# The order of GpSimd's work in the routed stage of a one-core mixture-of-experts decoder: scatter-adds between the two halves of a tile's low parts

**Trace summary.** The page is one execution under the profiler, slowest core; times in us unless marked ns, Lnnn a source line. Parts: engine busy times, 40 slices in busy tenths (PEclk is TensorE's granted clock), DMA queues, the critical chain, the costliest instruction groups (busy, mean ns, idle before and its releaser), DMA issues. The chain is left out here.

```text
span 1152.4 us, 32258 instructions
## 1 busy us (share of the span) xinstructions
PE 1055.9 (92%) x12782; PEld 988.2 (86%) x12782; DVE 837.6 (73%) x1396; ACT 617.5 (54%) x1266; POOL 530.3 (46%) x519
## 2 busy tenths in 40 slices
PE   3789999999999999999975999999999899998992
PEld 2678889989889989899865999998998899998992
DVE  1577787778777877778645744578798789888756
ACT  1245456555556555566544333466666567565636
POOL 4153333344334344344211477356556666456644
PEclk9899999999999999999986999999999999999997
DMA  7585455445554444441215432467877778886548
GB/s 208 100 190 107 82 102 115 115 105 104 123 103 103 107 94 82 94 67 38 94 38 167 146 108 102 136 203 212 262 228 218 219 229 255 228 243 190 146 82 236
DMA packets 292244, 166.49 MB, mean 144 GB/s; under 512 B 219712, under 2 KB 263232, under 8 KB 291264
## 3 DMA queue, kind: packets, MB, share of 16 engines
q1 hardware_dynamic: 276640, 140.77, 44.6%
q0 software_dynamic: 13872, 21.18, 9.2%
q10 hardware_dynamic: 1584, 2.49, 0.6%
HBM read 121.46 MB, written 52.30 MB: 151 GB/s over the span
## 5 line engine op out<-in xcount | busy, mean ns | idle before, releaser
L1763 POOL DMA_INDIRECT total_scratch<-kept_late,slot_meta x71 | 129.6, 1826 | 130.8 <-DMA slot_meta<-slots_scratch 66.1
L1595 DVE TENSOR_TENSOR prod<-kept_weights,up 128x512 f32<-128x512 f32 (+1 forms) x112 | 71.9, 642 | 87.0 <-PE up L1266 46.6
L1753 POOL TENSOR_TENSOR act_lo<-prod,act_hi 128x512 fp32r<-128x512 f32 x62 | 101.9, 1822 | 32.6 <-ACT act_hi L1366 32.6
L684 ACT ACTIVATE p3t<-psum 128x512 f32<-128x512 f32 x128 | 68.8, 596 | 88.5 <-PE psum L533 88.5
L1366 ACT ACTIVATE act_hi<-prod 128x512 fp32r<-128x512 f32 x94 | 59.3, 631 | 88.7 <-DVE prod L1595 88.5
L1342 ACT ACTIVATE we_hi<-w_raw 128x1024 fp32r<-128x1024 f32 x81 | 85.5, 1056 | 14.8 <-PE down L1288 14.8
L1359 ACT ACTIVATE kept_weights<-gate 128x512 f32<-128x512 f32 (+1 forms) x112 | 62.6, 559 | 52.2 <-PE gate L1266 44.7
L855 DVE TENSOR_REDUCE max<-psum 128x16 f32<-128x2048 f32 x32 | 73.3, 2292 | 18.2 <-PE psum L519 18.2
L935 POOL TENSOR_TENSOR ctx_lo<-ctx_t,ctx_hi 128x512 fp32r<-128x512 f32 x16 | 20.6, 1288 | 141.0 <-ACT ctx_hi L594 141.0
L374 PE MATMUL psum<-kept_room,x_hi 128*128 128x512 f32 (+1 forms) x256 | 62.8, 369 | 18.4 <-POOL x_lo L931 18.4
L1350 ACT ACTIVATE tok_hi<-turned,norm 128x256 fp32r<-128x256 f32 (+1 forms) x112 | 45.0, 453 | 61.3 <-PE turned L1243 61.3
(11 more groups left out here) (312 smaller groups left out, 3426.6 us busy)
## 6 DMA issues: line engine op xcount, KB each, us to landing
w_raw<-in_w_gate SPq DMA_DIRECT2D x27, 512.0 KB, 3.5
w_raw<-in_w_up SPq DMA_DIRECT2D x27, 512.0 KB, 5.1
w_raw<-in_w_down SPq DMA_DIRECT2D x27, 512.0 KB, 6.3
slots_scratch<-in_empty SPq DMA_DIRECT2D x35, 258.0 KB, 3.4
kept_weights<-slots_scratch SPq DMA_DIRECT2D x31, 258.0 KB
raw_gate<-in_w_gate SPq DMA_DIRECT2D x13, 512.0 KB, 3.7
h_rows<-in_w_up SPq DMA_DIRECT2D x13, 512.0 KB, 5.3
h_rows<-in_w_down SPq DMA_DIRECT2D x13, 512.0 KB, 6.5
```

What stands on the lines that cost most here:

```text
L684: act.activation(p3t[:, a, 4 * j:4 * j + 4, :], bank[f"s3t_{a}"][:, 512 * j:512 * (j + 1)].rearrange("p (h n) -> p h n", h=4), ACT.Exp)\
L1595: dve.tensor_tensor(used(prod[:, h, :], n), used(silu[:, h, :], n), used(up[h][:, :], n), ALU.mult).then_inc(prod_done, 1)
L1753: pool.tensor_tensor(act_lo[:, n % 2, h * FH:(h + 1) * FH, :], prod[:, h, :].rearrange("p (f n) -> p f n", f=FH), act_hi[:, n % 2, h * FH: ...
L1763: pool.indirect_dma_start(out=scratch["total"], out_offset=bass.IndirectOffsetOnAxis(ap=slot_meta[:, i % METAS, j, 0:1].bitcast(I32), axis=0),
```

**Old kernel.**

| | before |
|---|---|
| median of 3 runs | 1153.6 us (1153.34 to 1157.9) |
| the profiled execution, its time / its span | 1154.32 us / 1152.4 us |
| granted TensorE clock, mean | 0.972 |
| PE busy | 1055.9 us (92%) |
| DVE busy | 837.6 us (73%) |
| ACT busy | 617.5 us (54%) |
| POOL busy | 530.3 us (46%) |
| DMA in the 40 slices, tenths | 7585455445554444441215432467877778886548 |
| scatter-adds on POOL (L1763) | 129.6 us busy in 71, 130.8 us idle before them |
| low parts on POOL (L1753) | 101.9 us busy in 62, 32.6 us idle before them |

**Reference program.**

```python
h2 = rmsnorm(X, norm2_w).reshape(B * S, d)
probs = jax.nn.softmax(h2 @ router_w, axis=-1)
topw, topi = jax.lax.top_k(probs, TOP_K)
topw = jax.nn.softmax(topw, axis=-1)
combine = jnp.sum(jax.nn.one_hot(topi, N_EXPERTS, dtype=h2.dtype) * topw[..., None], axis=1)
shared = swiglu(h2, sh_gate, sh_up, sh_down)
gate = jnp.einsum('td,edf->etf', h2, e_gate)
up = jnp.einsum('td,edf->etf', h2, e_up)
eout = jnp.einsum('etf,efd->etd', jax.nn.silu(gate) * up, e_down)
spec = jnp.einsum('etd,te->td', eout, combine)
return X + (shared + spec).reshape(B, S, d)
```

**Patch.** The iteration of tile i makes the first low half, adds tile i - 2, and then makes the second low half. The adds thus run one tile later. In the iteration of a half tile, whose low part VectorE makes, GpSimd only adds tile i - 2. Two `add_tile` calls stand behind the loop instead of one. Work, waits and buffers are otherwise as they were.

```diff
                 for n in range(FIRST_TILE, AFTER_TILES):
+                    i = tile_of(n)
                     if not is_half(n):
                         routed_lo(n, 0)
+                    if i >= 2:
+                        add_tile(i - 2)
+                    if not is_half(n):
                         routed_lo(n, 1)
-                    if n > FIRST_TILE:
-                        add_tile(tile_of(n) - 1)
+                add_tile(TILES - 2)
                 add_tile(TILES - 1)
```

**Outcome.** The edit cost 0.66% of the run time.

| | before | changed |
|---|---|---|
| median of 20 runs each | 1151.88 us (1148.0 to 1161.08) | 1160.32 us (1154.82 to 1164.46) |
| the profiled execution, its time / its span | 1154.32 us / 1152.4 us | 1160.91 us / 1159.0 us |
| granted TensorE clock, mean | 0.972 | 0.972 |
| PE / DVE / ACT / POOL busy | 1055.9 / 837.6 / 617.5 / 530.3 us | 1054.0 / 821.8 / 620.6 / 536.7 us |

The changed kernel is slower: ratio 1.0066, 95% interval 1.0049 to 1.0083. TensorE and GpSimd do the same work in about the same time, and VectorE is even 15.8 us less busy. The difference lies in waits.

The account below looks back on a forecast made before the run. TensorE was taken to bound the routed tiles, though not alone: its up matmuls waited 19.2 us for VectorE's low part of the weights. Saving 11 of these gave 1153.6 - 11 = 1142.6, say 1143 us; range 1131 to 1156 us, 8 times in 10.

Parts of the forecast that it names:

- VectorE's subtraction takes three times as long beside two of GpSimd's low halves, and TensorE waits for it: Routed tiles: subtraction takes 3.75 us beside back-to-back low halves, 1.23 us elsewhere; up matmuls wait 19.2 us in all.
- the 11 us counted on: Routed tiles: part of the 19.2 us of up matmuls' waits for VectorE's low part of weights expected to go.
- The halves come back to back because the adds ahead of them wait for rows and landings: GpSimd, routed tiles: first half, ready earlier, stands behind the previous tile's adds, which wait for VectorE's rows and landings.
- the 26.1 us that the prediction read: GpSimd's adds: their waits for landings, as read from the profile of the kernel before.
- The second half comes 4 us later, but has room: Routed tiles: second half about 4 us later; its matmuls follow the next tile's gate and up; tight only ahead of half tiles.
- The adds one tile later cost nothing, as their rows are long ready and the tile before has mostly landed: Between the low halves: two adds of about 1.6 to 2 us, rows long ready, predecessor mostly landed; no cost counted.
- The end of the kernel stays: End of the kernel: nothing gained, as the order of the last adds stays.
- The strongest way to the other side was a late second half, 9 us: 31 full tiles: landing-delayed second half hits down matmuls or VectorE's subtraction, 0.3 us each, 9 us more, 1163 us.

**Why the prediction was wrong: the second half had no room.**

Forecast were 1143 us, 10.6 us under the median of the three runs known then. The changed kernel took 1160.32 us against 1151.88 us, a ratio of 1.0066 (1.0049 to 1.0083).

**The main cause.** The change takes one set of TensorE's stalls away and makes another that is larger. Gone are 19.2 us in which the up matmuls waited for VectorE's low part of the weights. New are 15.4 us ahead of the transposition of the half tiles' product and 13.6 us ahead of the down matmuls, 29.0 us against 1.6 us of such waits before. They come from GpSimd's second low half, which the down matmuls read and which now stands behind the issue of two adds, 3.6 us and more. A changed kernel in which no add waits for the landing of the tile before still had 23.3 of the 29.0 us, and with both halves put back ahead of the adds in that kernel these stalls were gone, so the issue time alone makes most of them. Per cycle of three full tiles and a half one, 36.7 us passed instead of 35.5; eight cycles lost 10.0 us, the seven full tiles ahead of them won 3.5 us, and the spans differ by 6.6 us. The adds' lag of one tile, the other half of the change, costs time of its own, as told below.

**Step by step.**

- *VectorE's subtraction takes three times as long beside two of GpSimd's low halves, and TensorE waits for it.* Right. The 19.2 us went, even more fully than the 11 us counted on. The Trainium skill ("SBUF — State Buffer", section "SBUF: two separate sides") has VectorE and GpSimd share one pair of ports under an exclusive lock, which a VectorE operation with two SBUF inputs needs as well. The traces agree: the subtraction took 1.22 us alone, 2.69 us where one low half had begun 0.3 us before it and 3.7 us beside two, but 1.23 us where it had begun first (at 772.23 us of the kernel before, with the low half beside it from 772.79 us). The product, with one input in PSUM, kept its 0.69 us beside a low half.
- *The halves come back to back because the adds ahead of them wait for rows and landings.* Half right. The old order with every other tile's adds sent to a second array, so that no tile waits for the landing of the one before, took 1125.45 us, 2.5% less, with a cycle of 32.4 us and none of these stalls, though the waits for rows and for `slot_meta` were still in it. So it was the landings, and they were far more than the 26.1 us that the prediction read: the 66.1 us which the profile puts down to the load of `slot_meta` are landings as well, 98.6 us in all from 755 to 1115 us.
- *The second half comes 4 us later, but has room.* This is the step that failed. It was argued from the full tiles, where it holds: ahead of the first half tile they ran without such a stall, 9.0 us each. Ahead of a half tile, VectorE has the half tile's product right behind its low part of the down weights, and the late second half falls on that low part (2.69 us instead of 1.22). Behind a half tile, ScalarE makes the first high part later (it is ready at 822.9 us, 5.7 us after GpSimd came free), so the adds and the second half start later too, and the down matmuls wait 1.5 us for it. This place the prediction did not name. It called the second half tight ahead of half tiles and put no price on that. There are 9 half tiles, and 29.0 / 9 is 3.2 us of stalls for each.
- *The adds one tile later cost nothing, as their rows are long ready and the tile before has mostly landed.* Wrong as well, and put at nothing without a price. The waits for landings fell only from 98.6 to 58.9 us. With both halves first and only the lag added, the kernel took 1179.62 us, a ratio of 1.0214. Without landing waits the lag cost 1138.47 - 1125.45 = 13.0 us, most of it by a pair of low halves back to back in each cycle, 10.8 us of stalls ahead of up matmuls. Two adds now stand between a full tile behind a half tile and the next one, where the old order has the half tile's single add.
- *The end of the kernel stays.* Right: from the last half tile's transposition to the end, 52.9 us in both.
- *The strongest way to the other side was a late second half, 9 us.* The late half was right, and the size nearly so, by luck. The prediction had it held up by a wait for a landing and sought it in every full tile. The issue time alone made 23.3 of the 29.0 us, and the loss was all in the neighbours of half tiles.

**How the parts add up.** Ratios to the kernel before:

| order | adds wait for the landing of the tile before | they don't | cost of these waits |
|---|---|---|---|
| both halves, adds of tile i - 1 (before) | 1 | 0.9751 | 2.5% |
| both halves, adds of tile i - 2 (lag alone) | 1.0214 | 0.9865 | 3.5% |
| half, adds of tile i - 2, half (changed) | 1.0066 | 0.9968 | 1.0% |

Without the landing waits the changed order is 0.9968 - 0.9751 = 2.2% slower than the old, about half by the lag and half by the place. With them it is 0.7% slower, as it is the order that suffers least from them: they cost it 1.0%, the old order 2.5%. So the change relieves the landing waits by some 1.5% and pays 2.2% for it. The waits themselves stand in the same order: 98.6 us in the kernel before, 58.9 us in the changed one and 128.4 us with the lag alone. The second array moves the adds to other addresses too; no run told that apart from the missing waits.

Part of what the landing waits cost is TensorE's clock. It has two levels, 2.4 and 1.2 GHz, and a granted clock of 0.5 is the lower. From 755 to 1115 us the mean granted clock was 0.99 before, 0.98 in the changed kernel and 0.95 with the lag alone, and in the three kernels without landing waits, whose routed tiles end sooner, it was 1.00 from 755 to 1070 us. In the changed kernel it fell to 0.5 at 920.6, 1029.9 and 1067.4 us, each time within 1.5 us of the end of a stall of 2.2 to 2.3 us; two other stalls, of 2.3 and 3.3 us, had no fall behind them. As an estimate from these figures, (0.99 - 0.95) x 360 us = some 14 us of the 25.6 us that the lag alone cost against the kernel before in the same rounds (1179.62 against 1154.07 us) are clock. No run held the clock apart from the stalls.

Not settled: why the lag alone has the most landing waits of all. Its adds also took longer to land, a median of 6.8 us against 6.1 us before and 5.4 us in the changed kernel, and no run held that apart. Nor was the place between the halves tried without the lag.

**What to carry to other kernels.**

On an engine that works in program order, an item moved forward is paid for by what now stands behind it: price its issue time against the slack at each kind of tile, the rare ones first, since a repeating pattern pays at its tightest place each time. Where each transfer waits for the landing of the last one, ask what that chain costs before reordering around it; here it was worth 2.5%, more than any order made up. And read every wait of the engine in question: here two thirds of the waits for landings stood under the name of a load. The chain can't just be dropped: the Trainium skill ("DMA: Bandwidth & Descriptors", section "Rules for kernel authors") has accumulating transfers to the same bytes lose each other's sums when they overlap; no run here shows that, and the two arrays used here would still have to be summed at the end, which no run timed.

**What the runs showed of the hardware.**

Adds of successive tiles in a chain, each behind the landing of the one before, came 10 to 11 us apart (809.95, 820.85 and 830.86 us), where a full tile takes TensorE 9.0 us. Of those, 4 to 5 us are issue and 6 us idle. An add that waited for a landing began 0.76 us after it, in each of 17 cases of the kernel before. A single low half of GpSimd cost VectorE's subtraction 1.5 us where it had begun 0.3 us before it and nothing where the subtraction began first; a pair cost 2.5 us.
